# A decoder layer with three attention parts: the first part rebuilt with direct queries and keys

**Profile.** One profiled execution on the slowest core, in us unless ns is written; L12 is line 12 of the kernel. 1 busy time (PEld: TensorE's weight loads), 2 busy tenths in 40 slices (PEclk: granted clock), 3 DMA queues, 4 the chain that ended last, 5 costly groups with the idle time before them and its releaser, 6 DMA issues.

```text
span 618.3 us, 13264 instructions; the slowest of 8 cores (608.0 to 618.3 us)
## 1 busy us (share of the span) xinstructions
PE 539.5 (87%) x4032; PEld 425.2 (69%) x4032; DVE 444.2 (72%) x1449; ACT 461.3 (75%) x1490; POOL 425.0 (69%) x456
## 2 busy tenths in 40 slices
PE   0589963878889999999999999999999999999855
PEld 0457743666668778787877878787787877778643
DVE  1166523546888898888888888888888888888722
ACT  0222324545789998999999998999989999998842
POOL 3140041423699999799979999799987999888610
PEclk9989997778899999999999999999999999999996
DMA  7711757200030130012200030001300121000000
GB/s 131 188 43 44 145 152 153 11 2 0 2 103 19 36 103 19 2 35 60 62 19 19 19 103 19 19 19 36 104 19 1 32 56 53 1 3 2 2 1 17
DMA packets 38673, 28.59 MB, mean 46 GB/s; under 512 B 12042, under 2 KB 33996, under 8 KB 38604
## 3 DMA queue, kind: packets, MB, share of 16 engines
q1 hardware_dynamic: 33628, 24.13, 15.6%
q10 hardware_dynamic: 4672, 3.09, 2.1%
q0 software_dynamic: 304, 0.53, 0.9%
HBM read 23.30 MB, written 4.44 MB: 45 GB/s over the span
## 4 chain that ended last, share of the span: by engine, by line
PE 64%; ACT 14%; DMA 5%; DVE 5%; ACTq 4%; POOL 4%; issue 4%; SPq 0%; DVEq 0%; POOLq 0%
PE bank L309 8%; PE bank L1073 7%; PE bank L1085 7%; PE bank_pair L1050 7%; PE bank L311 5%; PE bank L310 5%; PE bank L1037 5%; PE bank L1060 4%; ACTq L1548 4%; DMA pos_scratch<-pos_sb 4%; ACT p L1213 3%; PE bank L1140 3%; PE bank L344 3%; ACT L1181 2%; DVE uf L1371 2%
## 5 line engine op out<-in xcount | busy, mean ns | idle before, releaser
L1213 ACT ACTIVATE p<-p,mx 128x128 f32<-128x128 f32 x384 | 148.8, 394 | 2.2 <-DVE mx L1324 2.0
L1443 POOL TENSOR_TENSOR rot<-own_crossed 128x512 f32<-128x512 f32 x96 | 123.2, 1283 | 7.9 <-DVE own_crossed L1340 7.8
L1427 POOL TENSOR_TENSOR p<-p,ri 128x512 f32<-128x512 f32 x96 | 100.1, 1042 | 38.1 <-DVE ri L1346 37.3
L1340 DVE TENSOR_TENSOR own_crossed<-bank,rot_tab 128x1024 f32<-128x1024 f32 x96 | 116.8, 1217 | 1.5 <-ACT sq L1194 0.8
L1449 POOL TENSOR_TENSOR rot<-rot,rn 128x512 f32<-128x512 f32 x96 | 99.9, 1045 | 1.6 <-ACT rn L1202 0.8
L1324 DVE CUSTOM_DVE_ANT_0 p<-bank_pair,band_f 128x128 f32<-128x128 f32 x384 | 87.5, 283 | 12.7 <-PE bank_pair L1050 9.8
L1352 DVE COPY pTl<-bank 128x512 f32<-128x512 f32 x96 | 65.6, 683 | 12.0 <-PE bank L1060 12.0
L1213 ACT ACTIVATION_READ_ACCUMULATOR p<-p,mx 128x1 f32 x384 | 73.9, 192 | 0.0
L1050 PE MATMUL bank_pair<-qkT 64*128 64x128 f32 x768 | 69.0, 298 | 0.7 <-DVE mx L1324 0.4
L1050 PEld LDWEIGHTS bank_pair<-qkT 64*128 64x128 f32 x768 | 50.8, 187 | 25.8 <-issue 24.6
L1332 DVE TENSOR_REDUCE ss<-sq 128x8 f32<-128x512 f32 x96 | 63.4, 680 | 3.2 <-ACT sq L1194 3.1
(11 more groups left out here) (232 smaller groups left out, 1145.8 us busy)
## 6 DMA issues: line engine op xcount, KB each, us to landing
wqkv_raw<-in_L_ffn_Wqkv SPq DMA_DIRECT2D x36, 256.0 KB, 2.7
pos_scratch<-pos_sb SPq DMA_DIRECT2D x8, 510.0 KB, 7.9
wo<-in_L_ffn_Wo SPq DMA_DIRECT2D x6, 512.0 KB, 6.0
sc<-pos_scratch SPq DMA_DIRECT2D x8, 256.0 KB, 5.6
w_raw<-in_L_ffn_W SPq DMA_DIRECT2D x6, 341.0 KB, 4.8
w<-in_L_ffn_W SPq DMA_DIRECT2D x6, 128.0 KB
wq_raw<-in_L_attn_w_qs ACTq DMA_DIRECT2D x2, 256.0 KB, 5.4
wk_raw<-in_L_attn_w_ks ACTq DMA_DIRECT2D x2, 256.0 KB, 6.3
```

The source lines that it names most:

```text
L1213: last = nc.scalar.activation(p[:, n % 5, h, :], p[:, n % 5, h, :], ACT.Exp, bias=mx[:, n % 5, h:h + 1], scale=-1.0, accum_out=psums[:, n ...
L1340: nc.vector.tensor_tensor(own_crossed[:, n % 4, :, :, :].rearrange("p c (a h) n -> p c a h n", a=2), banks[n % 2][:, :].rearrange("p (a h ...
L1427: nc.gpsimd.tensor_tensor(p[:, n % 5, :, :], p[:, n % 5, :, :], ri[:, n % 5, :].unsqueeze(2).to_broadcast([128, G, T]), ALU.mult).then_inc ...
L1443: nc.gpsimd.tensor_tensor(halves(rot[:, n % 4, :, :]), halves(own_crossed[:, n % 4, 0, :, :]), halves(own_crossed[:, n % 4, 1, :, :])[:, : ...
```

**Starting point.**

| | us |
|---|---|
| time, median of 3 runs (lowest to highest) | 624.74 (619.39 to 667.72) |
| the profiled execution | 620.33 |
| its span, slowest core (fastest core) | 618.3 (608.0) |
| PE busy | 539.5 (87%) |
| PE weight loads busy | 425.2 (69%) |
| ACT busy | 461.3 (75%) |
| DVE busy | 444.2 (72%) |
| POOL busy | 425.0 (69%) |
| DMA moved | 28.59 MB |

**Computes.**

```python
# x: (32, 128, 128); ctx: (32, 128, 256); 8 heads, Dk = Dv = 128, R = 192, L = 128
# part 1a: relative attention with pre-norm
x = x + rel_attn(layernorm(x))
#   q = xn @ w_qs / sqrt(Dk) ; k = xn @ w_ks ; v = xn @ w_vs          (heads of 128)
#   R = positional_embed(2L-1, 192) @ w_rel_pos_k                     (255 x 128 a head)
#   logits = (q + rel_embed_bias) @ k^T + relative_shift((q + rel_pos_bias) @ R^T)
#   out = softmax(logits) @ v @ w_out + b_out
# part 1b: cross attention over ctx, 8 heads of 16, masked
x = x + cross_attn(ctx, layernorm(x), mask)
# part 2: SIX layers of local attention (16 heads of 64) and a gated MLP
z = layernorm(x)
for i in range(6):
    z = attn_layer(shift_tokens(z), Wqkv[i], q_scale[i], k_scale[i], Wo[i]) + z
    z = ffn_layer(shift_tokens(z), g[i], b[i], W1[i], b1[i], W2[i], b2[i]) + z
x = x + z
```

**Patch.** The folding of wq and wk is gone. Queries and keys of each head are multiplied out directly for all four sequences; both biases are added when a query is evicted (one copy for the scores, one rounded copy with its rest for the positions). The relative table R is formed for all heads, two heads at a time, rounded and split, and the positions are (q + bias) times R. Only wv and wo are still folded, four heads at a time. The set-up stages join the ordered lists of each engine. Loads are issued by need on three queues, and the two transposed bias loads of 4-byte elements become two row loads turned on TensorE. Both halves of the round trip through DRAM are issued one after the other, with weight groups 2 to 5 of layer 0 behind them. Scores, softmax and probabilities of the first attention go in eight units of four heads. The order lists of the layers are arranged anew too, with the same stages.

```diff
-            def prepare(h):      # per head: turn wq, wk, wv; R
...
-            def products(h):     # A = wq wk^T, M = wv wo, u = wk e, C = wq R^T, bias row
...
+            def relative(i):
...
+                for w in range(2):
+                    h = 2 * i + w
+                    out_ap = REL_PS[i % 2][:, w * NRP:(w + 1) * NRP]
+                    nc.tensor.matmul(out_ap, rel_a[:, h * DK:(h + 1) * DK], feat_a[:, :], start=True, stop=False)
+                    last = nc.tensor.matmul(out_ap, rel_b[:, h * DK:(h + 1) * DK], feat_b[:, :], start=False, stop=True)
+                last.then_inc(S1["rel_mm"], 1)
...
+            def queries(h):
...
+                nc.tensor.matmul(QUERY_PS[h % 2][:, :], wq_raw[:, h * DK:(h + 1) * DK], xhT[:, :, :].rearrange("p b n -> p (b n)"), start=True, stop=True).then_inc(S1["q_mm"], 1)
+
+            def keys(h):
...
+                nc.tensor.matmul(KEY_PS[h % 2][:, :], wk_raw[:, h * DK:(h + 1) * DK], xhT[:, :, :].rearrange("p b n -> p (b n)"), start=True, stop=True).then_inc(S1["k_mm"], 1)
+
+            def positions(h):
+                pe.wait_ge(S1["qp"], h + 1)
+                pe.wait_ge(S1["R"], h // 2 + 1)
+                for part, (kept, batches) in enumerate((("pos_first", (0, 1)), ("pos_last", (2, 3)))):
...
+                    for w, b in enumerate(batches):
+                        last = split_product(EARLY_PS[part][:, w * NRP:(w + 1) * NRP], [q[:, h % 2, b, :] for q in qp], [r[:, h, :] for r in R_w])
+                    last.then_inc(S1["pos_mm"], 1)
...
+            def keep_queries(h):
...
+                nc.scalar.activation(qp[0][:, h % 2, :, :].rearrange("p b n -> p (b n)"), QUERY_PS[h % 2][:, :], ACT.Identity, bias=biases[:, 1, h:h + 1], scale=1.0).then_inc(S1["q_kept"], 1)
+                nc.scalar.activation(qe[:, h, :, :].rearrange("p b n -> p (b n)"), QUERY_PS[h % 2][:, :], ACT.Identity, bias=biases[:, 0, h:h + 1], scale=SCORE_SCALE0).then_inc(S1["q_kept"], 1)
...
             for b in range(B):
-                sp.wait_ge(S1["pos"], B * (HALF // 2 * (j + 1) - 1) + b + 1)
+                sp.wait_ge(S1["pos_first" if b < 2 else "pos_last"], HALF * (j + 1))
                 sp.dma_start(pos_scratch[b, 0:T * H0 * NR].rearrange("(t h n) -> t h n", t=T, h=H0)[:, heads_of(j), :],
                              pos_sb[:, b, heads_of(j), :]).then_inc(pos_stored[b % 2], 16)
...
-            def sum_scores(b):
-                dve.wait_ge(S1["S_mm"], b + 1)
-                dve.wait_ge(shifted_in[b], 32)
...
+            def sum_scores(u):
+                b, j = divmod(u, 2)
+                dve.wait_ge(S1["S_mm"], u + 1)
+                dve.wait_ge(shifted_in[b][j], 16)
...
             sp.dma_start(*X_LOAD).then_inc(loaded_x, 16)
+            sp.dma_start(*REL_LOADS[0][0]).then_inc(loaded_rel[0], 16)
+            sp.dma_start(*QK_LOADS[0][1]).then_inc(loaded_qk[0], 16)
+            for dst, src in REL_LOADS[1]:
+                sp.dma_start(dst, src).then_inc(loaded_rel[1], 16)
+            for dst, src in QK_LOADS[1]:
+                sp.dma_start(dst, src).then_inc(loaded_qk[1], 16)
+            for dst, src in VO_LOADS:
+                sp.dma_start(dst, src).then_inc(loaded_vo, 16)
             for dst, src in INPUT_LOADS:
                 sp.dma_start(dst, src).then_inc(loaded_in, 16)
...
-            for j, loads in enumerate(HEAD_LOADS):
-                sp.wait_ge(loaded_heads[j], 16 * len(loads))
             for e in range(2):
                 load_weight_group(sp, 0, e)
             sp.dma_start(rot_base[:, :, :], rotary).then_inc(rot_in, 16)
-            part1_sync(sp, 0)
+            for j in range(2):
+                part1_sync(sp, j)
             for e in range(2, WEIGHT_GROUPS):
                 load_weight_group(sp, 0, e)
-            part1_sync(sp, 1)
             load_vectors()
```

More of the change, by code:

```diff
@@ L20 @@
 NR = 2 * T - 1
+NRP = NR + 1
 CTX = 256
@@ L179, in projection_slot @@
                 v.append(sb(f"wv_{part}_{slot}", [128, INNER], F32R))
+        with ExitStack() as early:
+            wq_raw, wk_raw, rel_a, rel_b, feat_a, feat_b, xh, vT, bias_raw = [early.enter_context(nc.sbuf_tensor(name, shape, F32)) for name, shape in (
+                ("wq_raw", [128, H0 * DK]), ("wk_raw", [128, H0 * DK]), ("rel_a", [128, H0 * DK]), ("rel_b", [NF - 128, H0 * DK]),
+                ("feat_a", [128, NRP]), ("feat_b", [NF - 128, NRP]), ("xh", [128, B, D]), ("vT", [128, H0 // 2, 128]), ("bias_raw", [2 * H0, DK]))]
         projection_slot(0)
@@ L239, in build @@
         mrow = sb1("mrow", [128, B, T])
+        with ExitStack() as early:
+            qp = [early.enter_context(nc.sbuf_tensor(f"qp_{part}", [128, 2, B, T], F32R)) for part in ("hi", "lo")]
         kexp = sb1("kexp", [128, HX // 2, B, T])
@@ L261, in build @@
[L261 to L272, removed]
+        with ExitStack() as early:
+            ctx_sb = early.enter_context(nc.sbuf_tensor("ctx_sb", [128, B, CTX], F32))
+            ctxT = early.enter_context(nc.sbuf_tensor("ctxT", [128, 2, B, T], F32))
@@ new lines, in build @@
+        p2 = sb1("p2", [128, 2, HX, T])
+        with ExitStack() as early:
+            wv_raw, wo_raw, src_raw, tgt_raw, outx_raw, mask_raw = [early.enter_context(nc.sbuf_tensor(name, shape, F32)) for name, shape in (
+                ("wv_raw", [128, H0 * DK]), ("wo_raw", [128, H0, D]), ("src_raw", [128, 2, CTX]), ("tgt_raw", [128, D]), ("outx_raw", [128, 2 * D]),
+                ("mask_raw", [B, T]))]
+        pT = sb1("pT", [128, H0, T])
+        p2T = sb1("p2T", [128, HX, T])
+        x1 = sb1("x1", [128, B, D])
@@ L314, in heads_of @@
             return slice(HALF * j, HALF * (j + 1))
+        REL_PS = [banks[0], banks[1]]
+        QUERY_PS = [banks[2], banks[3]]
+        KEY_PS = [banks[5], banks[6]]
         EARLY_PS = [banks[4], banks[7]]
[L321 to L338, removed]
@@ new lines, in bank_of_heads, with turn_biases, turn_inputs, turn_values @@
+        def bank_of_heads(bank):
+            return bank[:, :].rearrange("p (h n) -> p h n", h=HALF)
+        def setup_tensor(pe):
+            def turn_biases(_):
+                pe.wait_ge(loaded_bias, 16 * len(BIAS_LOADS))
+                pe.wait_ge(loaded_eye, 16)
+                nc.tensor.transpose(banks[6][:, 0:2 * H0], bias_raw[:, :], ident[0:2 * H0, 0:2 * H0]).then_inc(S1["turned_mm"], 1)
+            def relative(i):
+                pe.wait_ge(loaded_rel[i // 2], REL_AND_FIRST[i // 2])
+                if i >= 2:
+                    pe.wait_ge(S1["R"], i - 1)
+                for w in range(2):
[4 more added lines that the diff above has]
+                last.then_inc(S1["rel_mm"], 1)
+            def turn_inputs(_):
+                pe.wait_ge(S1["xh"], B)
+                pe.wait_ge(loaded_eye, 16)
+                for b in range(B):
+                    last = nc.tensor.transpose(banks[4][:, b * T:(b + 1) * T], xh[:, b, :], ident[:, :])
+                last.then_inc(S1["turned_mm"], 1)
+            def queries(h):
+                pe.wait_ge(S1["turned"], 2)
+                pe.wait_ge(loaded_qk[h // HALF], 32)
+                if h >= 2:
+                    pe.wait_ge(S1["q_kept"], 2 * (h - 1))
+                    pe.wait_ge(S1["qp"], h - 1)
+                nc.tensor.matmul(QUERY_PS[h % 2][:, :], wq_raw[:, h * DK:(h + 1) * DK], xhT[:, :, :].rearrange("p b n -> p (b n)"), start=True, stop=True).then_inc(S1["q_mm"], 1)
+            def keys(h):
+                pe.wait_ge(S1["turned"], 2)
+                pe.wait_ge(loaded_qk[h // HALF], 32)
+                if h >= 2:
+                    pe.wait_ge(S1["kh"], h - 1)
+                else:
+                    pe.wait_ge(S1["turned"], 1)
+                nc.tensor.matmul(KEY_PS[h % 2][:, :], wk_raw[:, h * DK:(h + 1) * DK], xhT[:, :, :].rearrange("p b n -> p (b n)"), start=True, stop=True).then_inc(S1["k_mm"], 1)
[3 more added lines that the diff above has]
+                for part, (kept, batches) in enumerate((("pos_first", (0, 1)), ("pos_last", (2, 3)))):
+                    if h:
+                        pe.wait_ge(S1[kept], h)
+                    elif part == 0:
+                        pe.wait_ge(S1["turned"], 2)
+                    for w, b in enumerate(batches):
+                        last = split_product(EARLY_PS[part][:, w * NRP:(w + 1) * NRP], [q[:, h % 2, b, :] for q in qp], [r[:, h, :] for r in R_w])
+                    last.then_inc(S1["pos_mm"], 1)
+            def turn_values(j):
+                pe.wait_ge(loaded_vo, 16 * len(VO_LOADS))
+                if j:
+                    pe.wait_ge(S1["vT"], j)
+                else:
+                    pe.wait_ge(S1["R"], H0 // 2)
+                for h in range(HALF):
+                    last = nc.tensor.transpose(banks[0][:, h * 128:(h + 1) * 128], wv_raw[:, (HALF * j + h) * DK:(HALF * j + h + 1) * DK], ident[:, :])
+                last.then_inc(S1["vT_mm"], 1)
+            def fold_values(j):
+                pe.wait_ge(S1["vT"], j + 1)
+                if j:
```

(105 more changed lines are left out.)

664 lines of the change are left out of this document (307 added, 357 removed).

**Effect.** Change in run time: -5.2%.

The kernel is faster: the ratio of its time to the time before is 0.9475, 95% interval 0.9409 to 0.9542. Its executions took 589.55, 589.65, 618.79 and 639.19 us.

The account below looks back on a forecast made before the run. Until the first softmax, loads, then TensorE, then the DRAM round trip were taken to bound the kernel. A 28 us gain, 26 kept, with layers unchanged, takes some 622 us to 597 us, 8 times in 10 between 585 and 610 us.

Parts of the forecast that it names:

- The start: Set-up: with loads issued by need, TensorE begins at about 10 us, with an estimated 0.83 MB loaded ahead of it.
- TensorE's work ahead of the last position: Before the last relative positions: TensorE's work shrinks to about 45 us, so they stand at about 56 us.
- The first whole sequence: First sum of scores: 56 us plus 7 for the store and 6 for the read gives 69 us, against 97.65 us.
- 28 us gained at that moment: At the first whole sequence: a gain of 28 us, of which 26 us were taken as kept to the end.
- the value products: First softmax: they now stand inside it instead of ahead of it, lengthening what follows; no size of their own given.
- The traffic of the round trip: DRAM round trip: 6.1 MB at 164 GB/s is 37 us, from near 38 to near 76 us, pacing little of the softmax.
- the loads between the halves: DRAM round trip: the second store and read follow without weight loads between; no size of its own given.
- The units of four heads: After the first whole sequence: they shorten what follows by a few us.
- The layers: Six layers: they stay, with TensorE busy 87.39 of 90 us; new orders win at most 3%, may lose 1%.
- What spoke most against the forecast: Layers and softmax: 4 us lost a layer and a stretched softmax cancel the gain, ending at 627 us; within 2% had 0.09.
- the 622 us from which the sum started: Whole kernel: the time before the change, some 622 us, from which the kept gain leaves 597 us.

**Why the prediction was right, and which of its steps were off.**

**The cause.** The kernel became faster by 30.5 us on the slowest core, and 24.1 us of that lie ahead of the last relative position, which is evicted at 58.9 us instead of 83.0. TensorE makes its first product at 9.4 us instead of 22.4, since the loads that it needs come first and ScalarE no longer issues sixteen loads until 25.0 us before its first eviction; and from there to the last position it needs 49.5 us instead of 60.6. In the mean of the cores this stretch shrank by 12.8 us, from 62.4 to 49.6. Of these, 5.3 us came with the loads alone, issued anew in the kernel before: there TensorE had idled for 1.9 to 2.2 us, and behind this gap its granted clock fell to 0.50, which cost an estimated 3.2 us in the mean; in the kernel after it reads 1.00 up to 75 us. The other 7.5 us are put down to the folding of wq and wk, with its turns and bias rows, which is gone; that part was not made alone, so its share is argued. It is net of the half pace at which TensorE starts, which lasts longer in the kernel after (14 us on the slowest core, against about 5). That this chain carries the time was shown, not only read: with the first product held back until all loads had landed (20.8 us on the core read) the span was 599.3 us instead of 587.8, all of the delay; with every key product computed twice, 8.2 us of added work, the last positions came 6.1 us later and the slowest core's span grew by 5.6 us.

**The start was predicted at about 10 us.** It was 8.3 to 9.9 us on the eight cores. This step was right. The new order of the loads alone, put into the kernel before, gave 9.2 us in the mean over the cores, but only 5.5 us on the slowest, as the cores then lay 18 us apart.

**TensorE's work ahead of the last position was put at about 45 us, and the last position at 56 us.** Measured: 49.5 and 58.9 us. The term was 4.5 us too small. The prediction had no term for the pace: the first 14 us of TensorE's work ran at half of it. The same product of the relative table takes 1.15 us from start to start at first and 0.63 us from 23.5 us on. By these two numbers the half pace costs 6.3 us (an estimate: 14.0 us times 1 - 0.63/1.15), more than the whole miss.

**The first whole sequence was predicted at 69 us.** It is summed at 72.2 us (68.1 to 72.7 over the cores), late by about as much as the last position. The gain at this moment is therefore 25.5 us and not the 28 us forecast.

**Of the 28 us gained at that moment 26 were to be kept: the rest would be shorter by a few us for the units of four heads, and longer by the value products, which now stand inside the softmax.** This is the term that failed: 30.5 us arrived, as what follows the first whole sequence became 5.0 us shorter instead of 2 us longer. The 28 us were too much by 2.5 and the rest too pessimistic by 7, and the two misses partly cancel, which was luck. The sum was hung on the first whole sequence, and this is not what paces the rest. Over the cores of the kernel after it is summed anywhere from 68.1 to 72.7 us, yet the first layer input comes 53.4 to 55.3 us after the last position. The value products ran mostly while the second half was on its way (evicted from 63.2 to 77.7 us). While the kernel before waited for its second half, TensorE was busy for 4.44 of 15 us; in the kernel after, from 60 to 75 us, for 13.53 of 15. The line before, core 2:

```profile
90.00:105.00 15.00, 4.44 (x25) 4.31 (x26) 4.93 (x6) 3.19 (x16) 0.09 (x1) 0.66 0.70 137
```

That the moved work costs nothing is not shown. With the halves issued together in the kernel before, the stretch from the last position to the first layer input took 51.5 us in the mean, and in the kernel after it takes 54.9. One place is seen on all its cores: near 77 us TensorE waits 1.5 to 2.3 us for GpSimd's scaling of the probabilities, which in GpSimd's order stands behind the spread of the cross attention's keys (3.60 us from 71.54 us on core 3).

Before, this stretch took up to 60.1 us, on the slowest core. SyncE issued four loads of weight groups between the halves of the round trip; with the halves issued together the stretch took at most 55.9 us, and 4.6 us less in the mean. The prediction named the loads between the halves, but gave them no number of their own, and the slowest core's 4.8 us were missing from it.

**The traffic of the round trip was to run from 38 to 76 us and to pace little.** Its first store was issued at 41.7 us and its last read by 80.2 us. VectorE waits 3.60 us for the second half before it sums the first whole sequence at 72.2 us, but the end hardly hangs on that moment, as said above. This step was nearly right.

**The units of four heads were worth "a few us".** About 2 us: with sums that wait for whole sequences, and the stages queued behind them moved ahead, the stretch took 56.1 us in the mean against 54.9. With the same wait and the orders left alone the kernel took 599.3 us, 10 us more; that is the price of unrelated work behind a blocked wait.

**The layers were to keep their time.** From the last part of the layer input to the end it is 439.7 us on the slowest core, against 440.9. What spoke most against the forecast, gaps of 4 us a layer from the new orders, did not come: TensorE is busy 87.71 of 90 us there, before 87.39.

**How far off the number was.** 597 us were forecast and the kernel took 589.6 us. Of the 7.4 us between them 4.5 are the kept gain that was put too small, 1.7 the 622 us from which the sum started where the profiled execution before took 620.33, and about 1 the rounding up of 622 less 26. How the 4.8 us behind the last position divide between the unbroken round trip and the other changes there, in the kernel after, was not isolated.

**What to carry to other kernels.**

Find the last product that a long transfer waits for, and read every microsecond ahead of it, the loads and the queue that issues them included, as time of the whole kernel; work that the transfer does not need belongs behind that product, into the transfer's shadow. Hang a sum on the moment whose distance to the end is the same on all cores, not on the next one in the chain: eight cores of one trace are eight samples. In fixed orders, put whatever does not need a transfer ahead of the first stage that waits for it, and when an experiment adds a wait, look at what stood behind it before reading its time. And before a shorter stretch of TensorE is put down to less work, compare its granted clock in both kernels.

**What the runs showed of the hardware.**

TensorE's first 14 us ran at half pace. The timeline of the kernel after:

```profile
12.87 1.22 PE L343 MATMUL bank<-feat_b,rel_b 64*128 64x256 f32 x2
...
25.27 0.70 PE L343 MATMUL bank<-feat_b,rel_b 64*128 64x256 f32 x2
```

On the eight cores it was 13.7 to 16 us. It was 14.0 us also when the start was held back to 20.8 us, where DMA was busy for 0.30 of that time instead of all of it, so the traffic of the loads is not what slowed TensorE. In the kernel before, it ended sooner, by about 5 us after the first product on five cores and by 8 to 9 us after it on the others. What sets its length stays open. The stretches of the kernel after, core 3, by half:

```profile
9.40:23.40 14.00, 13.98 (x25) 6.40 (x26) 0.69 (x1) 2.31 (x6) 5.60 (x9) 1.00 1.01 260
23.40:30.00 6.60, 6.60 (x27) 3.73 (x25) 2.73 (x5) 3.64 (x6) 0.00 (x0) 1.00 0.26 42
```

TensorE had done nothing before 9.4 us and had no gap after it. The pace is that of the lower of its two levels (1.2 and 2.4 GHz), while the granted clock of both stretches reads 1.00: in these traces the durations tell the pace at the start, and the granted clock does not. The Trainium skill, TensorE: Matmul & The Clock Gate, section "What's actually happening", says that the throttled state is the default one and activity releases it; the durations here agree, the granted clock of the profile does not show it. Later the granted clock does follow. In the kernel before it fell to 0.50 behind the gap of 1.9 to 2.2 us in TensorE's work near 35 us, on all eight cores, and stayed there for about 3 to 10 us with TensorE busy throughout; with that gap cut to 0.4 to 0.8 us it did not fall. The same stretch in the kernel after, core 3, has no such gap:

```profile
30.00:45.00 15.00, 14.87 (x67) 9.01 (x66) 8.79 (x15) 7.71 (x14) 0.00 (x0) 1.00 0.18 51
```

From 95 to 105 us of the kernel after, behind a stretch with TensorE busy for 2.1 of 5 us, the granted clock reads 0.50, as it does from 95 to 100 us in the kernel before.

Issuing loads held an engine for long. In the kernel before, ScalarE spent from 0.74 to 25.04 us on sixteen of them, 5.35 us on a single one, while DMA was 76 to 80% busy; with four loads it was done at 3.06 us (core 4). The Trainium skill, DMA: Bandwidth & Descriptors, section "Issuing engines are not separate DMA queues", says that issuing on several engines saves only the sequencer's time, usually small beside the transfer. Here that time was not small for an engine whose evictions stand behind its issues.
